# Token layers of a five-layer network: row maxima of the scores taken for two heads at a time instead of one

### What does this kernel compute?

```python
h = emb[x] + _POS_ENC[:L][None, :, :]
for l in range(N_LAYERS):                    # 4 layers, 8 heads, D_HEAD = 8
    q = jnp.einsum('bsd,hdk->bhsk', h, wq[l])
    k = jnp.einsum('bsd,hdk->bhsk', h, wk[l])
    v = jnp.einsum('bsd,hdk->bhsk', h, wv[l])
    scores = jnp.einsum('bhsk,bhtk->bhst', q, k) * scale
    w = jax.nn.softmax(scores, axis=-1)
    att = jnp.einsum('bhst,bhtk->bhsk', w, v)
    att = att.transpose(0, 2, 1, 3).reshape(B, L, D_MODEL)
    att = att @ wo[l] + bo[l]
    h = _layernorm(h + att, gamma[l], beta[l])
    ffn = jax.nn.relu(h @ w1[l] + b1[l]) @ w2[l] + b2[l]
    h = _layernorm(h + ffn, gamma[l], beta[l])
```

### What was edited?

In the first pass over the scores the unit is now a pair of heads. TensorE writes the tiles of both heads, one to each bank (four matmuls), and signals once; one VectorE instruction reads both banks, 128 x 1024 elements, and writes the four columns of maxima; TensorE waits for it before it writes the next pair. The pass over the exponentials is as before. The counts of the semaphores `scores` and `max` are smaller accordingly, and the tables of turns of PE, ACT, DVE and POOL are new strings throughout.

```diff
--- before.py
+++ after.py
@@ -187,8 +187,8 @@
     [("q_turned", 2 * TOK_LAYERS + 2), ("moe", 2)],
     [("att", TOK_LAYERS + 1), ("stream", 2)],
 ]
-OWN = {"dve": 125, "exp": 42, "hT": 21, "kT": 13, "k_parts": 10, "max": 42, "mv": 26, "oT": 11, "o_turned": 7,
-       "pool": 21, "proj": 9, "qkv": 5, "rstd": 15, "scores": 84, "turned": 22, "values": 12, "stored": 16}
+OWN = {"dve": 125, "exp": 42, "hT": 21, "kT": 13, "k_parts": 10, "max": 26, "mv": 26, "oT": 11, "o_turned": 7,
+       "pool": 21, "proj": 9, "qkv": 5, "rstd": 15, "scores": 68, "turned": 22, "values": 12, "stored": 16}
 FIRST, HOLDER, EACH = {}, {}, dict(OWN)
 for group in SHARED:
     at = 0
@@ -232,62 +232,60 @@
 
 TURNS = {
     "PE": (
-        "0000100010001001221101010010132003121220002200232130223311013103131312131132210223102231302223132230"
...
+        "0000101020120131321203102301200300020003201301113011201232111230321123032123013222313023330231231230"
...
     ),
     "ACT": (
-        "0123000111220000032300000000311100111112111221102230022313212233222303130332211333022233112123033002"
...
+        "0123000112123320300000000000011110112102231312201312130103223113222333220330132233110232233112213203"
...
     ),
     "DVE": (
-        "0000100000101012001000011121321211212121321231322302203323202302303030333331100001110112200022212102"
...
+        "0000102010110301020201203132312312312113123202022333303000011000001111122330002232323023311101102232"
...
     ),
     "POOL": (
-        "0001112002233311022000330001111002212211221132333002233311330022000003311110022221111001222333322333"
...
+        "0001121322330011220330000001111002233223311122231331220033112200330000011112222001113333222113332233"
...
     ),
     "SP": (
         "0123012301230123012300112233"
@@ -557,17 +555,17 @@
                 turn_pairs(qn[c], bt, "q_turned")
                 yield
                 wait("qTa")
-                for n in range(TOK_HEADS):
-                    if n < 2:
-                        wait("kT")
-                    else:
-                        pe.wait_ge(sig["max"][c], cnt.now("max") + n - 1)
-                    for t in range(TILES):
-                        last = pe.matmul(by_turns[n % 2][:, t * S:(t + 1) * S], qTa[c][:, n // 2, t * P:(t + 1) * P],
-                                         kT[c][:, n // 2, n % 2, :], start=True, stop=True)
+                wait("kT", 2)
+                for q in range(PAIRS):
+                    if q:
+                        wait("max")
+                    for a in range(2):
+                        for t in range(TILES):
+                            last = pe.matmul(by_turns[a][:, t * S:(t + 1) * S], qTa[c][:, q, t * P:(t + 1) * P],
+                                             kT[c][:, q, a, :], start=True, stop=True)
                     last.then_inc(sig["scores"][c], 1)
                     yield
-                cnt("max", TOK_HEADS)
+                wait("max")
                 wait("max_split")
                 turn_pairs(qn[c], bs, "q_turned")
                 yield
@@ -945,7 +943,7 @@
                     eng.copy(qTb[c][:, 2 * half:2 * half + 2, :].rearrange("p q s -> p (q s)"),
                              bs.bitcast(BF16)[:, half * 2 * S:(half + 1) * 2 * S]).then_inc(sig["qTb"][c], 1)
                 yield
-                cnt("scores", TOK_HEADS)
+                cnt("scores", PAIRS)
                 for n in range(TOK_HEADS):
                     wait("scores")
                     eng.activation(pr[c][:, n, :], by_turns[n % 2][:], ACT.Exp, scale=TOK_HD ** -0.5).then_inc(sig["exp"][c], 1)
@@ -1209,14 +1207,14 @@
                 wait("q_turned")
                 dve.tensor_copy(qTa[c][:].rearrange("p q s -> p (q s)"), bt.bitcast(BF16)).then_inc(sig["qTa"][c], 1)
                 yield
-                for n in range(TOK_HEADS):
+                for q in range(PAIRS):
                     wait("scores")
-                    dve.tensor_reduce(nm[c][:].rearrange("p (t h) -> p t h", t=TILES)[:, :, n],
-                                      by_turns[n % 2][:].rearrange("p (t s) -> p t s", t=TILES), X_AXIS, ALU.max, negate=True
+                    dve.tensor_reduce(nm[c][:].rearrange("p (t q a) -> p a t q", t=TILES, a=2)[:, :, :, q],
+                                      both[c][:].rearrange("p a (t s) -> p a t s", t=TILES), X_AXIS, ALU.max, negate=True
                                       ).then_inc(sig["max"][c], 1)
                     yield
 
-                wait("max", TOK_HEADS)
+                wait("max", PAIRS)
                 yield from step(dve.tensor_copy(qn[c][:, :, SPLIT_ROWS], nm[c][:]))
                 yield from step(dve.tensor_tensor(nr[c][:], nm[c][:], qn[c][:, :, SPLIT_ROWS], ALU.subtract))
                 yield from step(dve.tensor_copy(qn[c][:, :, SPLIT_ROWS + 1], nr[c][:]))
```

More of the change, by code:

```diff
@@ new lines @@
+        "0120323023101022131202132010200100302001320030312013122031122112321011233221120332103321331233302310"
+        "1321320021301302321010213213212031002300020030000132011302211302211223111032231122231023310323133230"
+        "3031231320012303013102201132132102010020030102300023010131201132201132211220131122031322230132313233"
+        "3233103102132032001103102310321021021023103201231203123123123013202302031030103013101032002110201022"
+        "1120213123102032122133132032003131300233023131011231201301332021202200102331233301023011321032013201"
@@ new lines @@
+        "2232103103321320120233230123131031202100103032020031203011230120322312102332001133123212120031002300"
+        "0203013021132021132021122311120233112223031203132313320330312313020123030131022031312201312030120300"
+        "1002000302033102110322113320211332021113320221133223330120312312300102120132303101223113022100132103"
+        "0210300200003203113012101322113302211133022113302221332210333120323213100123023023101022131202132010"
+        "2001003020013200303120131220131221123210112332011222313033213331233203103102312020330310102120130321"
@@ L250 @@
+        "0231230123103202131231213201032123023100300130210021100211032212032113201202231332103123102331233203"
+        "0103102032303123011221120212012303123303123001230123112230120301132103321023210123233003112323010120"
+        "21302310210021130223101223333333"
     ),
     "ACT": (
-        "0123000111220000032300000000311100111112111221102230022313212233222303130332211333022233112123033002"
-        "0000000000313100111131120111220011222221122203203312322310313333333212213300100230023300002000331001"
@@ new lines @@
+        "0000003000000120011221122112321011233221112003322331133322333010113322201313322123303000000000001201"
+        "1022112210221311102223311122320033132123333030123331120233112321323000000300000011120010121212211122"
+        "0311122023322312333212333333100120033211113322022000331003311212112203220303131330100200200210113112"
+        "3011223022122031332133033102301203120103013201201003213201032001321122303110332112200230300322213103"
+        "0303110001112001112003022301112220331122233311222333223332213310233213230000300000000121211002122122"
@@ new lines @@
+        "1311120223311122200333113223333030132331202133311223132030000000000001002113221133202113320021113322"
+        "2111333222033013122330121122333112231302003000000000011012113011220332211330021112332122333211223030"
+        "2331102132322331122132030000003000000120011221122112231011233221112033223311333223330010033122331110"
+        "1222203303300012113212112302230303311021002002003131210231121122022310332330331213203120301201230120"
+        "1230012312311220300311132002123310022112233303301123320011000111220002221113000222111002221132020113"
@@ L264 @@
+        "3223333333333333"
     ),
     "DVE": (
-        "0000100000101012001000011121321211212121321231322302203323202302303030333331100001110112200022212102"
[L267 to L280, removed]
@@ L281 @@
-        "3233102003010203213111121030322223112000032333002320301111011113301020202020010111212012121123333223"
-        "2323232003110222100013113303001112220011222333330101012223332233333232233333"
+        "0000102010110301020201203132312312312113123202022333303000011000001111122330002232323023311101102232"
+        "3202313101320001202212132313213212123120120330030303330110002020111112232322000113131330132222021033"
+        "1313021232010201020313231231121321222300330303030301122000010121212212330003333013121210212033230131"
@@ new lines @@
+        "0123012020012123132312311112223202033000303303311000202110100122210202331111001312310232132103222021"
+        "2101333313322132313220002330003003003000111311110101012221101222202022021012121333113333232131220033"
+        "3223200200333010130000000331133210002101101111111220231231101122220331223222301333302221220333330001"
+        "0233301033213200311211312130000200000311222230202000000033331223113111100011332211212111111202022320"
+        "3003013110023212323113222322000333333333000111222001122233302203312201020333012302323111132323212123"
```

(15 more changed lines are left out.)

### What does the profiler show before the change?

The page is one execution under the profiler, slowest core; times in us unless marked ns, Lnnn a source line. Parts: engine busy times, 40 slices in busy tenths (PEclk is TensorE's granted clock), DMA queues, the critical chain, the costliest instruction groups (busy, mean ns, idle before and its releaser), DMA issues.

```text
span 908.2 us, 19345 instructions
## 1 busy us (share of the span) xinstructions
PE 799.7 (88%) x7208; PEld 573.3 (63%) x7208; DVE 663.2 (73%) x2460; ACT 538.1 (59%) x1206; POOL 209.2 (23%) x533
## 2 busy tenths in 40 slices
PE   1589899989999999899699989898899999989986
PEld 1357566666668886566455666666657888756653
DVE  5696969879676767747779588987868676676573
ACT  2387787868633335534668778786873423654464
POOL 6212223222312211102401222213232121110220
PEclk9999999999999999899899999999999999979969
DMA  6000000000000000000000000000000000000000
GB/s 201 3 1 2 1 1 2 1 1 2 1 2 2 2 1 1 1 2 1 4 4 8 1 2 1 2 1 2 1 2 2 2 2 1 1 1 1 1 1 12
DMA packets 3551, 6.41 MB, mean 7 GB/s; under 512 B 2777, under 2 KB 2921, under 8 KB 3201
## 3 DMA queue, kind: packets, MB, share of 16 engines
q1 hardware_dynamic: 2946, 4.67, 1.7%
q0 software_dynamic: 512, 0.53, 0.3%
HBM read 4.59 MB, written 0.52 MB: 6 GB/s over the span
## 4 chain that ended last, share of the span: by engine, by line
PE 57%; DVE 22%; ACT 12%; issue 4%; POOL 2%; DVEq 0%; ACTq 0%; POOLq 0%
PE both L591 6%; DVE nm L1214 5%; PE both L531 4%; ACT pr L951 4%; PE both L566 4%; PE both L785 4%; PE both L816 3%; PE both L540 3%; PE both L615 3%; PE both L524 3%; PE both L580 3%; PE both L681 2%; PE both L695 2%; ACT rT L939 2%; PE both L846 2%
## 5 line engine op out<-in xcount | busy, mean ns | idle before, releaser
L1214 DVE TENSOR_REDUCE nm<-both 128x2 f32<-128x512 f32 x256 | 168.0, 681 | 22.9 <-PE both L566 22.2
L951 ACT ACTIVATE pr<-both 128x512 f32<-128x512 f32 x256 | 142.5, 610 | 10.6 <-PE both L580 9.3
L566 PE MATMUL both<-rT 128*128 128x256 bf16 x512 | 93.7, 279 | 13.6 <-DVE nm L1214 5.7
L580 PE MATMUL both<-rT 128*128 128x256 bf16 x512 | 91.4, 274 | 10.1 <-ACT pr L951 6.6
L1457 POOL TENSOR_SCALAR var<-mv 128x2 f32<-128x2 f32 x104 | 23.0, 221 | 319.5 <-DVE mv L1126 187.2
L1458 POOL TENSOR_TENSOR rstd<-var,minus_half 128x2 f32<-128x2 f32 x120 | 84.7, 707 | 9.4
L531 PE MATMUL both<-resident,hT 128*128 128x64 f32 (+3 forms) x416 | 76.7, 308 | 6.0 <-ACT hT L917 4.8
L531 PEld LDWEIGHTS both<-resident,hT 128*128 128x128 f32 x416 | 62.8, 204 | 18.4 <-ACT hT L917 7.3
L917 ACT COPY hT<-both 64x256 f32<-64x256 f32 x120 | 44.0, 372 | 48.6 <-PE both L524 47.7
L566 PEld LDWEIGHTS both<-rT 128*128 128x128 bf16 x512 | 41.9, 100 | 47.1 <-DVE nm L1214 20.0
L939 ACT COPY rT<-both 64x1024 bf16<-64x1024 bf16 x64 | 64.3, 1005 | 10.1 <-PE both L540 8.9
(11 more groups left out here) (243 smaller groups left out, 2066.9 us busy)
## 6 DMA issues: line engine op xcount, KB each, us to landing
resident<-packed SPq DMA_DIRECT2D x1, 2728.0 KB
resident<-packed SPq DMA_DIRECT2D x1, 621.6 KB
pr<-packed SPq DMA_DIRECT2D x1, 512.0 KB
out<-s SPq DMA_DIRECT2D x8, 64.0 KB, 1.7
tokens<-table,ids POOLq DMA_INDIRECT x16
rT<-nmT SPq DMA_DIRECT2D x16, 4.0 KB
rT<-nmT SPq DMA_DIRECT2D x8, 1.0 KB
pr<-packed SPq DMA_DIRECT2D x1, 102.0 KB
```

The costliest lines, as they stand in the source:

```text
L566: last = pe.matmul(by_turns[n % 2][:, t * S:(t + 1) * S], qTa[c][:, n // 2, t * P:(t + 1) * P], kT[c][:, n // 2, n % 2, :], start=True, st ...
L580: last = pe.matmul(by_turns[n % 2][:, t * S:(t + 1) * S], kT[c][:, n // 2, n % 2, t * P:(t + 1) * P], qTb[c][:, n // 2, :], start=True, st ...
L951: eng.activation(pr[c][:, n, :], by_turns[n % 2][:], ACT.Exp, scale=TOK_HD ** -0.5).then_inc(sig["exp"][c], 1)
L1214: dve.tensor_reduce(nm[c][:].rearrange("p (t h) -> p t h", t=TILES)[:, :, n], by_turns[n % 2][:].rearrange("p (t s) -> p t s", t=TILES), X ...
```

### What were the times without the change?

| what | value |
|---|---|
| three timed runs | 909.11, 910.46, 911.93 us |
| median | 910.46 us |
| the profiled execution | 910.14 us |
| its span | 908.2 us, 19345 instructions |
| mean granted TensorE clock | 0.968 |
| PE, DVE, ACT, POOL busy | 88%, 73%, 59%, 23% |
| chain that ended last, by engine | PE 57%, DVE 22%, ACT 12%, issue 4% |

### What was predicted before the run?

It took PE, busy 90% of the token-layer stretches, as tightest, with VectorE nearly as tight. Gains of 3 to 4 and 1 to 3 us less 1 to 3 us lost were summed to about -4.5 us: 906.0 us, range 890 to 924.

### Did it help?

The kernel now needs 2.6% more time.

| | before | after |
|---|---|---|
| median of four runs | 909.97 us | 934.37 us |
| lowest, highest | 909.11, 911.93 | 931.53, 934.82 |
| profiled execution | 910.14 us, span 908.2 | 934.58 us, span 932.8 |
| mean granted TensorE clock | 0.968 | 0.96 |

The changed kernel is slower by 24.4 us between the medians. The ratio, taken of the means, is 1.0258, 95% interval 1.0232 to 1.0285. That lies outside the forecast range.

A forecast was written before the change was run, and what follows sets the result against it.

The forecast's parts named there:

- The overlap lost inside a chain: Maxima pass: both banks held during the reduction, gaps mostly covered by the three other chains; 1 to 3 us lost.
- near 1 us on each of 128 pairs: Maxima pass: VectorE's wait per pair for four matmuls of 0.61 us and two handovers, to be covered by other chains.
- The handovers of about 0.2 us: Maxima pass: two handovers per pair, counted with four matmuls in VectorE's wait of near 1 us.
- "3 to 4 us" on the path: Token layers: time gained from shorter maxima, about 43 us of the chain at 8 to 10% less each.
- The "10 to 19 us" of VectorE: Maxima reductions: VectorE time saved over 128 pairs, at 0.08 to 0.15 us a pair.
- TensorE's gain of 1 to 3 us from fewer turns: Maxima pass: PE's turns halve and fewer of its waits end on a maximum; 1 to 3 us gained.
- The 22.9 us quoted for it: Maxima line: VectorE's own idle time ahead of it, cited for the gain from fewer PE waits.
- The way to the other side: A sixth of 1 us per pair uncovered, or order fitting delays worse: 20 us back, about 925 us; slower 0.32.

### Why was the prediction wrong?

The forecast was 906.0 us, 4.5 us faster; measured were 934.37 us, 24.4 us slower.

- **The main cause.** The pass for the maxima in pairs came with another order of work across the four chains, and that order is worse for the whole program. With the new tables of turns and with the matmuls, waits and reductions of single heads, as in the kernel before, the kernel took 934.0 us, the time of the changed kernel, against 911.2 us of the kernel before on the same chip. So 22.9 of the 24.4 us are there without any wide instruction and without any wait of a pair.
- **What that order consists of.** With the old tables and single heads, but the work of two heads put into one turn (a lump), the kernel took 922.2 us: 11.7 us for the lump. The other 11.2 us are what else the new tables changed.
- **Where the time is lost.** Nearly all of it before the token layers are over. Cut at equal counts of matmuls, the changed kernel loses 5.5 us over the first 3500 of 7208, 16.5 us over the next 1850, which hold the second pass through the token layers, and 2.6 us over the rest. With the old relative order put back behind the last maximum, the changed kernel took 930.0 us, and its last 794 matmuls 123.5 instead of 128.8 us; the granted clock there was 0.82 in the changed kernel, 0.89 in the kernel before and 0.90 with the old order put back. Whether that clock cost time was not told apart. For most of the loss it is ruled out: in the token layers it was 1.00 and 0.99 after and 0.98 before, and the kernel with the old order put back was at 1.2 GHz for some 56 us of its span, the kernel before for 58 us, and it still took 19.2 us longer.
- **Why one would choose such an order.** In the old tables the pairs cost far more. The pair program took 941.0 us there, 18.1 us more than single heads in lumps (29.8 against 11.7 us over the kernel before), and 1001.3 us where TensorE met the wait for the pair at the first head's turn, with 72.2 us of waiting on maxima. In the new tables pairs cost 1.5 us more than single heads (24.4 against 22.9 us), which is within the noise: 6.6 us for the coupling of the two banks (940.6 against 934.0 us, both with narrow reductions), less 5.0 us that the wide instruction saves. Put in behind the pairs, the new tables even gain 5.4 us. So the order is not a fault beside the change but part of its price. Whether some other tables would let the pairs run at a gain was not tried.
- **The step that failed: the new order of work stood in the sum at nothing.** The tables were new throughout and the diff showed it, but the sum has a term for the reductions, one for TensorE's waits and one for the overlap inside a chain, and none for the order across the chains. It is worth 22.9 us. The forecast took the four chains as a pool: of the gaps inside a chain it said that the three other chains would "mostly" keep the engines busy. Every engine here has one fixed order over all chains. When VectorE's next piece is the softmax output of a chain, it waits for that chain, and it waited 48.4 us in this place instead of 5.9. In its longest wait, 8.87 us, ScalarE was busy 8.06 us: the chains had come into the same phase, and TensorE and ScalarE carried the load together while VectorE had nothing to do. That this bunching is how the order costs its time is argued from the traces: single heads in the new tables have the same starts and the same wait (49.1 us), but no run changed the spacing alone. The Trainium skill, in "Perfetto Trace Analysis", section "Optimization Strategy", says that where the most-contended engine changes over time, interleaving the regimes may help. The traces here agree from the other side: the maxima are VectorE's regime and the exponentials ScalarE's, and where the chains bunched, VectorE was busy 304 us in two stretches of 200 us in the token layers instead of 323.
- **The overlap lost inside a chain, charged at 1 to 3 us: too low.** It is 6.6 us in the tables made for pairs. Its working put near 1 us on each of 128 pairs, of which the other chains cover most; that much holds in those tables. In the old tables they do not. The handovers of about 0.2 us in that working stand in no row quoted for them.
- **The wide instruction: its length right, its saving on VectorE too high.** "One of 1024 should take about 1.20 us" measured 1.219, and "3 to 4 us" on the path measured 5.0 us (the changed kernel against the one with two narrow reductions per pair, uncertain by some 4 us). The "10 to 19 us" of VectorE measured 7.9 us in the same tables; its busy time on the line fell by 14.1 us against the kernel before, but part of that came with the order, as single heads in the new tables have 161.5 us there instead of 168.0. So a larger share of a smaller saving reached the time than was forecast, and that 5.0 us lie near 3 to 4 is partly luck. The rows here read PSUM, and 421 ns at 256 elements and 681 at 512 leave about 160 ns. That agrees with the first figure and not with the second, and the measurement decides.
- **TensorE's gain of 1 to 3 us from fewer turns: wrong.** Its waits on maxima rose from 5.7 to 18.6 us (from 20.0 to 31.8 before the weight loads). The 22.9 us quoted for it were VectorE's waits for TensorE, which did fall, to 11.1 us; they were the wrong side of the handover.
- **The sum.** The terms, 3 to 4 and 1 to 3 us gained and 1 to 3 us lost, give -3.5 us at their middles, not the -4.5 us that were added up. That does not bear on the miss.
- **The way to the other side** was named rightly in kind, lost cover or an order that fits the real delays worse, with 925 us as its time. It was given as a sixth of 1 us per pair, a number with no row behind it, and it came out 9 us too low.

What stays open: which property of the new tables costs the 11.2 us beyond the lump, and how much of the 4 to 5 us that they lose over the last 794 matmuls is the clock.

### What carries over to other kernels?

In a program whose engines each follow one fixed order over several chains, an instruction that merges two units of work is priced in three parts: its own saving (here 5 us), the buffer that is now held for both (6.6 us in an order made for it), and the reordering of everything else that this asks for (22.9 us). The third is the largest here, and it shows in no row of the merged line; look for it where another engine waits for a chain as a whole, and in the spacing of the chains over time. Before such a merge, run the old instructions in the new order, and the new instructions in the old order: the parts do not add up freely, as the pair cost 18.1 us in the old order and 1.5 us in the new one. And a double buffer that looks like slack inside one chain (two banks used in turn) may be what lets the fixed order hold.

To find where a reordered program loses time, cut the two traces where equally much work is done, and not at the last start of one line. Here the last starts of the maxima put 10.8 us of the loss behind the token layers, and the cut at equal counts of matmuls 2.6 us.

### What did the runs show of the hardware that was not expected?

The order of work alone moved the granted clock. The changed kernel and the one with the old order put back behind its last maximum have the same instructions, and over their last 794 matmuls the clock was 0.82 in the one and 0.90 in the other. Over whole executions it was 0.960 to 0.965 in four of the one and 0.970 to 0.976 in four of the other. In the changed kernel it fell when TensorE, after 106 matmuls in 10 us, had only 43 in the next 10.

One reduction of 1024 elements alone takes 1219 ns, two of 512 take 2 x 681 = 1362 ns by their mean durations, which looks like 143 ns saved per pair, or 18 us over 128. Back to back they overlap, and the saving is smaller. The line below has three wide ones in a row on VectorE in the changed kernel, 1.16 us each, where the kernel before did three narrow ones in 1.88 us, 0.63 us each:

```profile
103.81 3.48 DVE L1212 TENSOR_REDUCE nm<-both 128x4 f32<-128x1024 f32 x3
```

That is 0.09 us per pair. The busy time of the line, in the same tables, fell by 161.8 - 153.9 = 7.9 us, or 0.06 us per pair, and the kernel by 5.0 us. So the mean durations, with 0.14 us per pair, overstate what merging saves about twofold: instructions in a row follow each other faster than their durations say, the narrow ones every 0.63 us instead of 0.68 and the wide ones every 1.16 us instead of 1.22.

A reduction over two banks at once, 128 x 1024 from PSUM, ran at the same rate per element as over one: 1219 - 681 = 538 ns for the 512 further elements, 1.05 ns each, where 681 - 421 = 260 ns for 256 is 1.02. The bank border costs nothing that could be seen. The Trainium skill, in "PSUM — Partial Sum Buffer", section on bank collisions, asks that each bank be guarded by a semaphore between two engines. All kernels here keep to that, so the wide read holds both banks for its whole length, and no run shows what happens otherwise.
